# One ordered stream over four batch items in the dense attention stage, with sparse scores copied to SBUF first

## The edit

The four hardware loops are gone. A function `stage_order` writes one list of jobs for the whole stage, all four items, each with a time in units of steps; every engine walks through that same list and does its own part of each job (`task`). Exponentials stand at n + e/8, weighings at n + 1.15 and n + 1.40. The 128 maxima of an item are spread unevenly over 32 steps (`TILES`), nine steps ahead of their exponentials (`MAX_LEAD`), so that 51 lie before the item's first step and inside the steps of the item before. Sparse scores of the next item, counts and choice of this one, and output of the last one lie beside exponentials too. For the first item the sparse tiles come nine steps earlier still, ahead of all maxima.

All other PSUM work (13 kinds of job) shares two slots of two banks, banks 2 and 3 and banks 4 and 5, strictly in turn; two pairs of semaphores count fills and reads. Other edits: ACT copies sparse scores raw into `sc` in SBUF with their sum, squares them from there, and DVE takes the maximum from there; half of each round of counts is on ACT and half on DVE (20 and 20, then 8 more on DVE); the two subtractions of each split go from DVE to POOL; weights are no longer scaled, but the sparse output, once, on POOL; sparse output is made with weights stationary, eight 128-column matmuls a tile, copied by DVE, and added to the dense output on PE by matmuls with the identity, with `wo` and its bias scaled beforehand; x is read from `xT` without a copy; values have 9 columns a head instead of 32 (and no zeroing), in two buffers; split parts, transposed weights and the result have memory of their own (`shared`) instead of lying in `PT`.

```diff
+MAX_LEAD = 9
+TILES = (7, 7, 6, 7, 3, 7, 3, 7, 4, 5, 5, 3, 5, 2, 4, 6, 2, 4, 3, 2, 3, 3, 1, 3, 4, 1, 1, 1, 1, 4, 7, 7)
+STEPS = {
+    "project": (-22.4, -21.39),
+    "part_high": (-20.86, -19.96),
+    "part_rest": (-20.83, -18.72),
...
+    "load_heads": (-9.55, -5.84, 0.35, 3.79),
+    "sparse": (-8.67, -7.67, -6.67, -4.67, -4.55, -3.67, -1.92, -1.67),
...
+    "select": (20.58, 21.24, 22.28, 22.38, 24.44, 25.2, 26.48, 28.51),
+    "turn_weights": (21.21, 21.58, 22.59, 24.84, 25.08, 27.21, 27.33, 29.33),
+    "sparse_out": (22.43, 23.55, 24.55, 25.55, 26.55, 27.55, 28.55, 30.55),
...
+    "out": (38.04,),
+    "store_out": (42.13,),
+}
+def max_times():
+    return [c - MAX_LEAD + (j + 0.75) / TILES[c] - 0.06 for c in range(NSTEP) for j in range(TILES[c])]
+def stage_order():
+    steps = []
+    for n in range(B * NSTEP):
+        steps += [(n + e / 8, "exp", n, e) for e in range(2 * GH)]
+        steps += [(n + 1.15 + 0.25 * c, "weigh", n, c) for c in range(2)]
...
+            early = 9 if b == 0 and name in ("sparse", "sparse_project") else 0
...
-        Vd = sb("Vd", [P, NBLK, H3, 32])
+        Vd = sb("Vd", [P, 2, NBLK, H3, DH + 1])
...
+        for job in order:
+            if job[0] in SLOT_JOBS:
+                place[job] = (len(place) % 2, len(place) // 2 + 1)
...
+                def await_place(*job):
+                    s, count = place[job]
+                    if count >= 2:
+                        pe.wait_ge(emptied[s], count - 1)
...
-                            mm = pe.matmul(ps[32 * h4:32 * h4 + 32, 6 + c], Vd[:, kb, GH * g + h4], PT[:, n % 2, h4, c * HALF:(c + 1) * HALF],
-                                           start=(kb == 0), stop=(kb == NBLK - 1), skip_group_check=True)
+                            mm = pe.matmul(ps[32 * h4:32 * h4 + DH + 1, 6 + c], Vd[:, n // NSTEP % 2, kb, GH * g + h4],
+                                           PT[:, n % 2, h4, c * HALF:(c + 1) * HALF], start=(kb == 0), stop=(kb == NBLK - 1), skip_group_check=True)
...
-                        act.activation(d[:, i], scores, ACT.Exp, bias=nsmax[:, i:i + 1], accum_out=Z[:, i:i + 1]).then_inc(w_a, 1)
-                        act.activation(junk_a[:, 0], scores, ACT.Identity, bias=nsmax[:, i:i + 1], accum_out=s1[:, i:i + 1]).then_inc(w_a, 1)
-                        act.activation(junk_a[:, 1], scores, ACT.Square, bias=nsmax[:, i:i + 1], accum_out=s2[:, i:i + 1]).then_inc(w_a, 1)
+                        act.activation(sc[:, i % 2], slot(*job), ACT.Copy, accum_out=s1[:, i:i + 1]).then_inc(empties(*job), 1)
+                        await_emptied(act, *job)
+                        act.activation(d[:, i], sc[:, i % 2], ACT.Square, accum_out=s2[:, i:i + 1]).then_inc(w_a, 1)
+                        act.wait_ge(nsmax_v, n + 1)
+                        act.activation(d[:, i], sc[:, i % 2], ACT.Exp, bias=nsmax[:, i:i + 1], accum_out=Z[:, b % 2, i:i + 1]).then_inc(w_a, 1)
...
-                        dve.tensor_reduce(smax[:, i:i + 1], banks(SPARSE[i]), AX_X, ALU.max).then_inc(smax_v, 1)
+                        dve.tensor_reduce(smax[:, i:i + 1], sc[:, i % 2], AX_X, ALU.max).then_inc(smax_v, 1)
...
+                        pool.tensor_tensor(qf[:, i], qf[:, i], part[:, i, 0], ALU.subtract).then_inc(split_p, 1)
...
+                        pool.tensor_tensor(part[:, i, 2], qf[:, i], part[:, i, 1], ALU.subtract).then_inc(split_p, 1)
...
+                        pool.tensor_tensor(so[:], so[:], rz[:].unsqueeze(2).to_broadcast([P, NBLK, P]), ALU.mult).then_inc(so_p, 1)
...
+                for step in order:
+                    task(*step)
```

More of the change, by code:

```diff
@@ L1215 @@
 NSTEP = NG * NBLK
+NMAX = NSTEP * GH
 RANKS = 8
@@ new lines @@
+MAX_TURN = (1.18, 2.12, 1.7, 0.28)
+PLACES = {"count": [(j, t) for j in range(NMV) for t in range(HB)], "tile": [(i, part) for i in range(NBLK) for part in range(3)]}
+def max_times():
[5 more added lines that the diff above has]
+        steps += [(n + 1.15 + 0.25 * c, "weigh", n, c) for c in range(2)]
+    times = max_times()
+    for b in range(B):
+        n0 = b * NSTEP
+        steps += [(n0 + times[k], "max", b, k) for k in range(NMAX)]
+        steps += [(n0 + times[32 * g + 31] + MAX_TURN[g], "turn_max", b, g) for g in range(NG)]
+        for name, when in STEPS.items():
+            early = 9 if b == 0 and name in ("sparse", "sparse_project") else 0
+            at = PLACES.get(name, [(i,) for i in range(len(when))] if name not in SINGLE else [()])
+            steps += [(n0 - early + t, name, b) + a for t, a in zip(when, at)]
+    return [step[1:] for step in sorted(steps, key=lambda step: step[0])]
@@ L1306, in dense_attention_stage, with slot, await_filled, await_emptied @@
         NST, NPO = 4, 6
+        NWA = 2
         PAIRS = [(h4, i) for h4 in range(GH) for i in range(NBLK)]
[L1308 to L1323, removed]
+        order = stage_order()
+        place = {}
+        for job in order:
+            if job[0] in SLOT_JOBS:
+                place[job] = (len(place) % 2, len(place) // 2 + 1)
+        def slot(*job):
+            return banks(2 + 2 * place[job][0])
+        def await_filled(engine, *job):
+            s, count = place[job]
+            engine.wait_ge(filled[s], count)
+        def await_emptied(engine, *job):
+            s, count = place[job]
+            engine.wait_ge(emptied[s], count)
+        def fills(*job):
+            return filled[place[job][0]]
+        def empties(*job):
+            return emptied[place[job][0]]
         nc.disable_value_cache = True
@@ new lines, in _, with whole @@
+                pe.wait_ge(made, 4 + RANKS)
+                pe.wait_ge(made_v, 3)
+                def await_place(*job):
+                    s, count = place[job]
+                    if count >= 2:
+                        pe.wait_ge(emptied[s], count - 1)
+                def whole(job, lhsT, rhs, rows=P):
+                    for c in range(2):
+                        mm = pe.matmul(slot(*job)[0:rows, c * HALF:(c + 1) * HALF], lhsT, rhs(slice(c * HALF, (c + 1) * HALF)), start=True, stop=True)
+                    mm.then_inc(fills(*job), 1)
@@ L1811, in search @@
+                def search():
+                    work, eight = below[0][:], top[:, 0]
+                    for i in range(NBLK):
+                        dve.tensor_scalar(work, d[:, i], 1.0, None, ALU.mult).then_inc(slow_v, 1)
+                        dve.wait_ge(slow_v, 1)
+                        dve.sem_clear(slow_v)
+                        with dve.Fori(0, TOPK // RANKS):
                             dve.max(eight, work).then_inc(slow_v, 1)
                             dve.wait_ge(slow_v, 1)
-                            dve.memset(top[:, 0, TOPK % RANKS:], 0.0).then_inc(slow_v, 1)
+                            dve.match_replace(work, eight, work, 0.0).then_inc(slow_v, 1)
```

881 lines of the change are left out of this document (446 added, 435 removed).

## What the kernel has to compute

```python
qkv = src @ in_proj_w.T + in_proj_b                  # 16 heads of 8
scores = q @ k^T / sqrt(8);  attn = softmax(scores)  # dense
dense_output = (attn @ v) @ out_proj_w.T + out_proj_b
aw = softmax((src @ Qp.T) @ (src @ Kp.T)^T / sqrt(64))      # one head, 1024 x 1024
keep the int(1024 * 0.2) = 204 largest of each row, divide by their sum
sparse_output = sparse_attn @ (src @ Vp.T)
x = layernorm(src + sig * dense_output + (1 - sig) * sparse_output), then a feed-forward layer
```

## The kernel as it stood

| | us |
|---|---|
| median of 3 runs | 3331.02 (3327.53 to 3331.38) |
| profiled execution, its own time | 3328.86 |
| its span, first to last instruction | 3327.1 |
| busy over the span: PE, DVE, ACT, POOL | 2673.2, 2320.8, 1791.8, 748.2 |
| mean granted TensorE clock | 0.902 of full |
| dense attention stage in the span | 1690 to 3081 |

### One profiled run, no edit

One profiled execution on the slowest core, in us unless ns is written; L12 is line 12 of the kernel. 1 busy time (PEld: TensorE's weight loads), 2 busy tenths in 40 slices (PEclk: granted clock), 3 DMA queues, 4 the chain that ended last, 5 costly groups with the idle time before them and its releaser, 6 DMA issues. The chain is left out here.

```text
span 3327.1 us, 39243 instructions
## 1 busy us (share of the span) xinstructions
PE 2673.2 (80%) x11792; PEld 1109.6 (33%) x11792; DVE 2320.8 (70%) x3158; ACT 1791.8 (54%) x3130; POOL 748.2 (22%) x501
## 2 busy tenths in 40 slices
PE   6677766679998979998858887888788878887786
PEld 2222222246665346655321223222322232222332
DVE  6998799766665366665349784878497858785244
ACT  5333623346665446665436674667466746675353
POOL 3676267643332033331020000000000000000111
PEclk8778778889999989999977999799979997999898
DMA  2231223200000000000010001000100010000100
GB/s 92 76 107 64 73 77 100 81 10 1 1 1 28 0 7 1 1 1 1 0 49 35 2 1 63 22 2 1 58 27 2 2 53 32 2 2 20 45 13 13
DMA packets 29730, 97.05 MB, mean 29 GB/s; under 512 B 5684, under 2 KB 6816, under 8 KB 26912
## 3 DMA queue, kind: packets, MB, share of 16 engines
q1 hardware_dynamic: 28944, 92.38, 8.1%
q10 hardware_dynamic: 576, 2.10, 0.2%
HBM read 81.49 MB, written 12.98 MB: 28 GB/s over the span
## 5 line engine op out<-in xcount | busy, mean ns | idle before, releaser
L1627 ACT ACTIVATE d_PT<-d_ps 128x512 f32<-128x512 f32 x1024 | 562.5, 595 | 296.4 <-PE d_ps L1463 291.8
L1691 DVE TENSOR_REDUCE d_mx<-d_ps 128x1 f32<-128x1024 f32 x512 | 599.7, 1219 | 126.4 <-PE d_ps L1442 125.9
L1442 PE MATMUL d_ps<-d_KS,d_QS 96*128 96x512 bf16 x1024 | 354.6, 435 | 78.7 <-DVE d_mx L1691 54.3
L1463 PE MATMUL d_ps<-d_QS,d_KS 128*128 128x512 bf16 x1024 | 358.5, 394 | 56.0 <-ACT d_PT L1627 43.6
L222 PE MATMUL m_ps<-m_hC,m_ident 128*128 128x512 f32 x512 | 316.8, 755 | 104.2 <-POOL m_hC L216 94.3
L414 ACT ACTIVATE m_ps<-m_dt,m_neg_a 128x512 f32<-128x512 f32 x256 | 176.5, 691 | 324.3 <-DVE m_hs L568 211.7
L1982 POOL MEMSET f_mean_w<- 128x128 f32 x1 | 0.2, 209 | 1371.9 <-POOLq L1326 1371.9
L1472 PE MATMUL d_ps<-d_PT,d_Vd 128*32 128x512 f32 x2048 | 279.6, 620 | 11.6 <-ACT d_craw L1622 8.9
L216 POOL TENSOR_TENSOR m_hC<-m_hs,m_Cs 128x1024 f32<-128x1024 f32 x86 | 211.0, 2460 | 195.7 <-DVE m_hs L568 184.5
L781 POOL TENSOR_TENSOR l_t<-l_t 128x512 f32<-128x512 f32 x128 | 162.3, 1268 | 411.4 <-DVE l_t L1102 411.4
L814 PE MATMUL l_ps<-l_wqk,l_hT 128*128 128x512 f32 x256 | 148.3, 663 | 93.0 <-DVE l_hT L1086 84.6
(11 more groups left out here) (315 smaller groups left out, 4762.9 us busy)
## 6 DMA issues: line engine op xcount, KB each, us to landing
m_Cs<-m_scratch_c SPq DMA_DIRECT2D x64, 512.0 KB, 3.8
m_xpad<-m_scratch_b SPq DMA_DIRECT2D x32, 512.0 KB, 4.9
d_KS<-d_scratch_qk SPq DMA_DIRECT2D x16, 576.0 KB
d_QS<-d_scratch_qk SPq DMA_DIRECT2D x48, 192.0 KB
d_scratch_qk<-d_PT SPq DMA_DIRECT2D x30, 256.0 KB, 3.0
xT<-in_xT SPq DMA_DIRECT2D x4, 512.0 KB, 3.6
l_tab<-in_l_tables SPq DMA_DIRECT2D x2, 1024.0 KB, 4.8
summed<-d_PT ACTq DMA_DIRECT2D x4, 512.0 KB, 8.2
```

What stands on the lines that cost most here:

```text
L1442: mm = pe.matmul(ps[:, 2 + 2 * (k % 2) + c], QS[0:KQ, h, i * P:(i + 1) * P], KS[0:KQ, h, c * HALF:(c + 1) * HALF], start=True, stop=True)
L1463: pe.matmul(ps[:, e % 2], KS[:, h, kb * P:(kb + 1) * P], QS[:, h, c * HALF:(c + 1) * HALF], start=True, stop=True).then_inc(st_mm, 1)
L1627: act.activation(PT[:, n % 2, h4, c * HALF:(c + 1) * HALF], ps[:, e % 2], ACT.Exp).then_inc(exp_a, 1)
L1691: dve.tensor_reduce(mx[:, k:k + 1], banks(2 + 2 * (k % 2)), AX_X, ALU.max).then_inc(max_v, 1)
```

## Forecast, written ahead of the run

No engine was full; DVE's floor was highest in the new list, 247 us an item. 1811 + 1102 + 16 = 2929 for the stage's end instead of 3081, so 3331 - 152 = 3179 us, range 3090 to 3265.

## Timing with the edit

The kernel now needs 5.2% less time.

The changed kernel takes **3154.97 us** (median of 4 runs, 3152.18 to 3155.43) against 3329.28 for the kernel before (3324.5 to 3331.38): ratio **0.9477**, 95% interval 0.946 to 0.9493, so 174 us less. The forecast was 3179, in a range from 3090 to 3265. The profiled execution took 3152.18 with a span of 3150.4.

The account below looks back on a forecast made before the run.

Parts of the forecast that it names:

- First exponential: Start of the dense stage: sparse tiles at 4.0 us each, then 51 maxima; first exponential at 1811, 14 us later.
- End: After the last weighing: only the last context and output remain, 16 us instead of 47.7.
- The four items: First exponential to last weighing: 281 + 285 + 285 + 251 = 1102 us, from bins of engine work.
- I take the same place for the new list: Items: old step lay 0.83 from one-step to half-step bins; the same for the new list gives 285 per middle item.
- The addition of 12 for its last steps: Last item's last nine steps: 5.5 us floor plus sparse outputs and transposes, 68 us instead of 56 in the bins.
- In steps 0 to 20 DVE: Steps 0 to 20 of an item: DVE decides the time, 146 us against PE's 121.
- Rival (a): Items: the list keeps DVE fed, PE filling both slots meanwhile; two-step bins, 997 instead of 1102, 3074 us; chance 0.20.
- rival (b): Items: two slots in strict turn couple engines tighter than a half step; quarter-step bins, 1186, 3263 us; chance 0.12.
- Raw sparse scores: Sparse tiles copied raw to SBUF: no work goes, PSUM pair free after 1.1 us instead of 4.6; SBUF reading priced at nothing.
- (d): Weighing: nine-column matmuls lose their side-by-side run, 3628 us, or new thresholds start the search; slower; chance 0.08.
- Unrolling: Whole stage without the loop: costs nothing, since one loop pass already fetches 13 instruction blocks.
- (c): POOL's subtractions and scalings hold DVE up through the shared port lock: 49 us, giving 3228; chance 0.06.

Follow-up runs that it names:

- the even maxima: Against the changed kernel: four maxima in every step instead of the uneven numbers, beginning 10.1 steps ahead instead of nine; 3232.95 us.

## Review

### Why the number was near, and which steps did not hold

**The total** was 24 us too high (3179 against 3155), and the terms say where. First exponential 1811 forecast, 1808.8 measured; but the stage begins 2.6 us earlier in this profile, so from its start it is 121.2 where 121 was forecast. Two misses cancel in that: the first maximum is 3 earlier, as the sparse tiles come every 3.72 us and not 4.0, and from it to the first exponential 66.2 us pass, not 63. End 16, measured 15.6. The four items 281, 285, 285, 251 forecast, 283.2, 283.2, 283.2, 230.9 measured. So the whole miss seems to lie in the last item. It does not.

**The step that failed** is "I take the same place for the new list": one coupling, 0.83 of the way from one-step to half-step bins, everywhere. The same bins cut at step 21 of a middle item give 154 (one step) and 169 (half step) for steps 0 to 20, so 167, and 116 and 119, so 119, for steps 21 to 31. Measured were 145 and 138. The first part is some 21 us too dear, the second some 19 too cheap, and in a middle item they cancel: that 285 met 283.2 is luck. The last item has the first error (164 by the bins, 145.1 measured) and not the second, as no maxima of a successor fill its steps 21 to 31: 20 us of the 24. The addition of 12 for its last steps was right in size: 75 by the bins and 12 make 87, and 85.8 are measured.

**"In steps 0 to 20 DVE"** did not hold either. The work counted for DVE there, 146, agrees with the stretch's 145, and 97% busy looks like a proof. The Trainium skill (Perfetto Trace Analysis, Identifying the Most-Contended Engine) would say the same: the engine with the highest occupancy is to be improved first. Here the measurement decides otherwise: 30 us less of DVE's work there changed next to nothing. With that work gone PE and ACT in turn took the same time, and half a weighing's worth came back when PE had one less a step. Rival (a) was nearer to these steps: its reason, that PE can fill both slots while DVE reads SBUF, fits DVE's 4.7 us of idle time.

**Steps 21 to 31** are as rival (b) said, coupled more tightly than a half step: sparse tiles and the order of who waits at them. Which engine's work sets their 138 us stays open. Halved maxima gave 9.5, thinner outputs 0.6 (at a lower clock), both together 13.9, and a place for one DVE instruction 0.3 or 0.15 of a step behind its tile 0 or 7.

**Raw sparse scores** were priced as work alone, "so no work goes". That is right (1220 for 1225 ns), and the zero for reading SBUF held, as did the 0.03 us on the square (0.04). But the slot's shorter hold, which the prediction named, was given no term of its own: with ACT's freedom to copy before DVE's maximum it is worth 63 us. The 0.83 came from a step without sparse tiles and could not hold it.

**Rivals that fell.** (d): the nine-column weighings run side by side, and no search ran. (c): DVE's instructions beside POOL keep their length, see below. Unrolling fetched no more: the instruction queue q8 moved 99 packets in the whole execution, 104 before.

### What to carry to other kernels

An engine that is 97% busy in a stretch need not set its length: shorten its work alone, and see whether the stretch moves. A coupling factor calibrated on one step is a fact about that step; price a list by stretches with different jobs, since errors of opposite sign cancel in the total and appear where one stretch is missing. Where engines walk one list in order, the place of a single waiting instruction matters: at 0.15 of a step behind its tile it gave seven us an item, at 0.3 nothing, with the same idle time taken away. So a wait removed from one engine must be looked for on the next. And a run that is to move one engine's work can bring in a wait of its own, as the even maxima did; look for it before the difference is read.

### What the hardware showed that was not expected

The granted clock rose with the change, which the prediction had left out: 0.99 over an item, where it was 0.91. In the kernel before, between the items, where PE fed little but maxima to a full DVE, it stood at the lower level, 0.50 (1.2 GHz). The same window of the changed kernel, inside an item, has 1.00 (2.4 GHz). The kernel before comes first:

```profile
2110.00:2136.00 26.00, 20.60 (x42) 3.20 (x42) 25.10 (x31) 8.81 (x17) 0.00 (x0) 0.50 0.01 2
```

```profile
2110.00:2136.00 26.00, 22.78 (x118) 6.88 (x116) 25.41 (x44) 23.61 (x43) 0.00 (x0) 1.00 0.01 3
```

The other way round, it was lower in some stretches where PE had less to do: 0.94 instead of 0.99 in steps 21 to 31 with thinner outputs, and 0.95 with one weighing, where they even became longer (128.5 to 131.5 us) with eleven weighings of 1.0 us less to do. That less work for PE is enough is not shown: with one weighing steps 0 to 20 kept 1.00 with 23 us less.

POOL's second subtraction takes 2.13 us, but once in each of the first three items 3.27. From the timelines of POOL and DVE:

```profile
2185.44 2.13 POOL L1466 TENSOR_TENSOR d_shared<-d_qf,d_shared 128x1024 bf16<-128x1024 f32 x1 [0.19 <-ACT d_shared L1622]
2194.55 3.27 POOL L1466 TENSOR_TENSOR d_shared<-d_qf,d_shared 128x1024 bf16<-128x1024 f32 x1 [6.97 <-ACT d_shared L1622]
...
2194.55 1.27 DVE L1876 SCALAR_TENSOR_TENSOR d_Ks<-d_d,d_thr 128x1024 f32<-128x1024 f32 x1
```

The long one begins together with a DVE filter that reads SBUF twice; the filter keeps its 1.27 us and POOL is 1.14 longer. The Trainium skill (SBUF — State Buffer, SBUF: two separate sides) calls the port pair that GpSimd shares with VectorE an exclusive lock, held for the whole instruction by whoever starts first, a VectorE instruction with two SBUF inputs among them. The trace agrees, and here it is POOL that is held, off the path. Rival (c) had the right lock on the wrong engine.
